# Logits of eight tiles in four column groups, shorter variances, and other orders in two routing stages

## The diff under test

- Statistics: the variance takes four VectorE operations in place of seven, 1/std and the new `shift` (minus mean times 1/std) five and a sum ahead, in place of five without it. Normalizing is x times 1/std plus `shift`.
- ScalarE normalizes groups of four tiles: 1, 2, 3 of eight in the first routing (none before), and all but group 6 in the second (0 to 3 before). The exponential's table is loaded early.
- Logits are made for eight tiles at once: four products (two halves of the features by two groups of tiles) go to four column groups 32 apart of one PSUM bank, one copy takes all, and a product with a 0/1 matrix `both` turns them back and adds the two halves.
- In the second routing the statistics come in three parts: batch three, and two quarters. The last heads' reciprocals go straight to eight lanes, TensorE spreads them with a 0/1 matrix, and VectorE divides from PSUM. The projection's pairs and the turns stand in another order.
- In the attention the division of the third batch's last part stands earlier in GpSimd's queue.

The core of the diff:

```diff
+        "both": kit.sb("both", [3 * APART + EXP, 2 * EXP]),
...
+    link(nc.gpsimd.memset(c["both"][:], 0.0))
+    for z in range(4):
+        a, to = z * APART, z // KD * EXP
+        link(nc.gpsimd.tensor_copy(c["both"][a:a + EXP, to:to + EXP], c["ident"][a:a + EXP, a:a + EXP]))
...
-def variance_of(nc, link, mean, stats, tmp, root_ready):
+def variance_of(nc, link, stats, tmp, root_ready):
+
 
     me, qe, mo, qo = stats[:, :, 1], stats[:, :, 2], stats[:, :, 4], stats[:, :, 5]
-    a, b, ve = tmp
-    link(nc.vector.tensor_tensor(mean, me, mo, ALU.add))
-    link(nc.vector.tensor_scalar(mean, mean, 0.5, None, ALU.mult))
+    a, b, ve, _ = tmp
     link(nc.vector.tensor_tensor(a, me, mo, ALU.subtract))
-    link(nc.vector.tensor_tensor(a, a, a, ALU.mult))
     link(nc.vector.tensor_tensor(b, qe, qo, ALU.add))
-    link(nc.vector.tensor_scalar(b, b, 1.0 / D, LN_EPS, ALU.mult, ALU.add))
-    nc.vector.scalar_tensor_tensor(ve, a, 0.25, b, ALU.mult, ALU.add).then_inc(root_ready, 1)
-
-
-def rstd_of(nc, link, rstd, tmp, act_ready, done=1):
-
-    a, b, ve = tmp
+    link(nc.vector.scalar_tensor_tensor(a, a, D / 4, a, ALU.mult, ALU.mult))
+    nc.vector.scalar_tensor_tensor(ve, a, D * LN_EPS, b, ALU.add, ALU.add).then_inc(root_ready, 1)
+
+
+def rstd_of(nc, link, stats, rstd, shift, tmp, act_ready, done):
+
+
+    a, b, ve, twice = tmp
+    link(nc.vector.tensor_tensor(twice, stats[:, :, 1], stats[:, :, 4], ALU.add))
     nc.vector.wait_ge(act_ready, done)
     link(nc.vector.reciprocal(a, rstd))
-    link(nc.vector.tensor_tensor(b, a, a, ALU.mult))
+    link(nc.vector.scalar_tensor_tensor(b, a, -0.5 / D, a, ALU.mult, ALU.mult))
     link(nc.vector.tensor_tensor(b, b, ve, ALU.mult))
-    link(nc.vector.tensor_scalar(b, b, -0.5, 1.5, ALU.mult, ALU.add))
-    link(nc.vector.tensor_tensor(rstd, a, b, ALU.mult))
+    link(nc.vector.scalar_tensor_tensor(rstd, b, 1.5, a, ALU.add, ALU.mult))
+    return nc.vector.scalar_tensor_tensor(shift, twice, -0.5, rstd, ALU.mult, ALU.mult)
...
-    HALVES = [slice(0, U), slice(U, NT)]
+    PARTS = [slice(0, U), slice(U, NT)] if r == 0 else [slice(0, U), slice(U, U + U // 2), slice(U + U // 2, NT)]
+    H = G // 2
...
+        BY_ACT = (1, 2, 3) if r == 0 else (0, 1, 2, 3, 4, 5, 7)
+        BY_DVE = [g for g in range(G) if g not in BY_ACT]
...
-                    sp.dma_start(inverses_of(tail["inv_dram"], last_heads), divisors[:]).then_inc(inv_out, 16)
-                    sp.wait_ge(inv_out, 16)
-                    for z in range(2):
-                        load_inverses(sp, tail["inv"][z], tail["inv_dram"], ALL_HALVES - 2 + z, KD - 1, o_in[z])
+                    sp.dma_start(by_head[:].rearrange("h (l c) -> h l c", c=PER_LANE),
+                                 divisors[:]).then_inc(heads_in, 16)
                     sp.wait_ge(averaged, 2)
...
-                        pool.wait_ge(o_in[z], 2 * 16)
-                        nc.gpsimd.tensor_tensor(tail["mean"][z][:, KD - 1, :], tail["mean"][z][:, KD - 1, :],
-                                                tail["inv"][z][:, KD - 1, :], ALU.mult).then_inc(averaged, 1)
+                    link(nc.gpsimd.memset(spreader[:], 1.0))
+                    link(nc.gpsimd.affine_select(out=spreader[:], in_=spreader[:], compare_op=ALU.is_ge, fill=0.0,
+                                                 base=0, pattern=[[1, P]], channel_multiplier=-HD))
+                    nc.gpsimd.affine_select(out=spreader[:], in_=spreader[:], compare_op=ALU.is_ge, fill=0.0,
+                                            base=HD - 1, pattern=[[-1, P]], channel_multiplier=HD).then_inc(spreader_made, 1)
...
+                def average(z):
+                    dve.wait_ge(spread, z + 1)
+                    dve.wait_ge(o_in[z], 16)
+                    of = tail["mean"][z][:, KD - 1, :]
+                    nc.vector.tensor_tensor(of, of, spread_ps[:, z, :], ALU.mult).then_inc(averaged, 1)
 
                 if tail:
...
+                    variances(0)
                     dve.wait_ge(sums_in, 16)
                     nc.vector.reciprocal(divisors[:], divisors[:]).then_inc(inverted, 1)
...
+                    deviations(0)
+                    nc.vector.memset(lgT_ps[:], 0.0).then_inc(blank, 1)
+                    add_pair(0)
+                    add_pair(1)
+                    pair_stats(0)
+                    average(0)
+                    average(1)
+                    pair_stats(1)
+                    add_pair(2)
+                    add_pair(3)
+                    pair_stats(2)
+                    pair_stats(3)
+                    dve.wait_ge(stats_done, 2 * PAIRS)
+                    variances(1)
+                    add_pair(4)
+                    deviations(1)
+                    dve.wait_ge(deviated, 2)
+                    add_pair(5)
+                    pair_stats(4)
+                    pair_stats(5)
+                    add_pair(6)
+                    pair_stats(6)
+                    add_pair(7)
+                    pair_stats(7)
                     dve.wait_ge(stats_done, NT - IN_ATTENTION)
...
+                    variances(2)
+                    deviations(2)
+                    dve.wait_ge(deviated, 3)
+                    normalize(6)
                 else:
...
+                    nc.vector.memset(lgT_ps[:], 0.0).then_inc(blank, 1)
+                    for part, tiles in enumerate(PARTS):
                         for t in range(NT)[tiles]:
                             if t % (NT // 4) == 0:
                                 dve.wait_ge(c["x_in"][t // (NT // 4)], 16)
                             tile_stats(nc, c, t).then_inc(stats_done, 1)
                         dve.wait_ge(stats_done, tiles.stop)
...
+                        variances(part)
+                        deviations(part)
+                        dve.wait_ge(deviated, part + 1)
+                        for g in BY_DVE:
+                            if tiles.start <= g * 4 < tiles.stop:
+                                normalize(g)
                 dve.wait_ge(c["made"], 1)
...
+                def taken(h):
+                    act.wait_ge(lgT_done, h + 1)
+                    if h >= 2:
+                        act.wait_ge(logits_done, h - 1)
+                    nc.scalar.copy(lgT[h % 2][:], lgT_ps[0:3 * APART + EXP, :]).then_inc(lgT_ready, 1)
...
+                def exp_table():
+                    nc.scalar.activation(warm[:], rstd[:, 0:1], ACT.Exp, scale=0.0)
...
                 roots(0)
+                act.wait_ge(deviated, 1)
                 if r == 0:
...
                     normalize(1)
                     turned(0)
                     normalize(2)
...
                     turned(1)
                     normalize(3)
+                    roots(1)
+                    taken(0)
+                    turned(2)
+                    turned(3)
+                    exp_table()
                     taken(1)
...
+                    turned(4)
+                    turned(5)
+                else:
+                    for g in range(G // CH):
+                        normalize(g)
                     roots(1)
...
+                    turned(0)
+                    act.wait_ge(deviated, 2)
+                    normalize(4)
+                    turned(1)
+                    normalize(5)
+                    roots(2)
+                    taken(0)
+                    turned(2)
+                    turned(3)
+                    act.wait_ge(deviated, 3)
+                    normalize(7)
+                    taken(1)
+                    exp_table()
+                    turned(4)
+                    turned(5)
+                taken(2)
+                exponentials(0)
+                turned(6)
+                turned(7)
+                taken(3)
+                exponentials(1)
+                for z in range(len(W_PARTS)):
+                    weights_high(z)
...
-                def logits(g):
-                    pe.wait_ge(xnT_ready, g + 1)
-                    if g:
-                        pe.wait_ge(lgT_ready, g)
-                    for k in range(KD):
-                        last = nc.tensor.matmul(lgT_ps[0:EXP, :], wg[:, k, :], xnT[g % 2][:, k, :], start=(k == 0), stop=(k == KD - 1))
+                def logits(h):
+                    pe.wait_ge(xnT_ready, 2 * h + 2)
+                    if h:
+                        pe.wait_ge(lgT_ready, h)
+                    else:
+                        pe.wait_ge(blank, 1)
+                    for z in range(4):
+                        last = nc.tensor.matmul(lgT_ps[z * APART:z * APART + EXP, :], wg[:, z % KD, :], xnT[z // KD][:, z % KD, :], start=True, stop=True)
                     last.then_inc(lgT_done, 1)
 
-                def turn_back(g):
-                    pe.wait_ge(lgT_ready, g + 1)
+                def turn_back(h):
+
+
+                    pe.wait_ge(lgT_ready, h + 1)
```

(113 more changed lines are left out.)

93 lines of the change are left out of this document (15 added, 78 removed).

## The computation

```python
def moe(x):                                   # E=8 experts, K=2 choices, capacity 1280
    probs = softmax(x @ Wg)
    top_vals, top_idx = top_k(probs, 2)
    loc = rank of each (choice, row) within its expert   # cumsum of the one-hot choices
    keep = loc < C
    gates = top_vals * keep / max(sum(top_vals * keep), 1e-9)
    hid = einsum('ech,ehf->ecf', rows of each expert, W_in); a, g = split(hid)
    out_e = einsum('ecf,efh->ech', gelu(a) * g, W_out)
    return sum over choices of out_e[expert, loc] * gates
x = x + 0.5 * moe(layernorm(x))
x = x + attention(layernorm(x))               # scores, tanh term, softmax, V, Wo
x = x + 0.5 * moe(layernorm(x))
```

## The kernel as it stood

| what | value |
|---|---|
| median of 3 runs | 1674.87 us (1668.58 to 1676.4) |
| profiled execution: own time, span | 1672.63 us, 1670.9 us |
| TensorE busy, share of the span | 1467.2 us, 88% |
| VectorE busy | 1029.0 us, 62% |
| ScalarE busy | 705.6 us, 42% |
| GpSimd busy | 678.5 us, 41% |
| mean granted TensorE clock | 0.932 |

### Profiler output for the unedited kernel

The page is one execution under the profiler, slowest core; times in us unless marked ns, Lnnn a source line. Parts: engine busy times, 40 slices in busy tenths (PEclk is TensorE's granted clock), DMA queues, the critical chain, the costliest instruction groups (busy, mean ns, idle before and its releaser), DMA issues. The chain is left out here.

```text
span 1670.9 us, 25093 instructions
## 1 busy us (share of the span) xinstructions
PE 1467.2 (88%) x8708; PEld 1083.9 (65%) x8708; DVE 1029.0 (62%) x2570; ACT 705.6 (42%) x1095; POOL 678.5 (41%) x633
## 2 busy tenths in 40 slices
PE   5399999999735799999999999999874999999994
PEld 2288888999634455555555555555533988888884
DVE  7655555555365677777777778875355656555651
ACT  3233333333222146666556656655542333333331
POOL 1155556654332443333333332234203455565533
PEclk9699999999957679999999999999985999999997
DMA  8344445443257936666567578452173344444425
GB/s 276 111 113 86 97 102 102 98 95 43 32 180 218 252 110 173 164 166 172 160 159 185 147 189 257 140 161 83 45 238 83 84 97 97 91 74 94 98 32 132
DMA packets 125838, 218.77 MB, mean 131 GB/s; under 512 B 20256, under 2 KB 86304, under 8 KB 122592
## 3 DMA queue, kind: packets, MB, share of 16 engines
q1 hardware_dynamic: 89104, 166.09, 34.2%
q0 software_dynamic: 30720, 42.62, 15.8%
q10 hardware_dynamic: 5904, 8.66, 1.8%
HBM read 131.08 MB, written 90.18 MB: 132 GB/s over the span
## 5 line engine op out<-in xcount | busy, mean ns | idle before, releaser
L1863 ACT ACTIVATE a_wts<-a_s_psum 128x1024 f32<-128x1024 f32 (+1 forms) x384 | 300.8, 809 | 183.7 <-PE a_s_psum L1980 181.7
L785 POOL DMA_INDIRECT sums<-e_res,e_sum_row x160 | 253.4, 1584 | 288.4 <-ACT e_res L906 262.8
L1739 DVE CUSTOM_DVE_ANT_0 a_m_psum<-a_m_psum,mask 128x128 f32<-128x128 f32 (+3 forms) x512 | 249.0, 502 | 131.5 <-PE a_m_psum L1955 123.7
L1955 PE MATMUL a_m_psum<-a_kp,a_qp 96*128 96x512 f32 (+2 forms) x768 | 289.4, 411 | 25.2 <-DVE a_parts L1739 9.8
L1955 PEld LDWEIGHTS a_m_psum<-a_kp,a_qp 96*128 96x128 f32 x768 | 149.4, 197 | 145.2 <-DVE a_parts L1739 61.5
L236 POOL DMA_INDIRECT e_slots<-normalized,e_token x160 | 164.8, 1030 | 181.5 <-DVE e_token L528 128.3
L894 ACT ACTIVATE e_act_a<-e_a_psum 128x512 f32<-128x512 f32 (+1 forms) x192 | 101.3, 528 | 277.6 <-PE e_a_psum L970 277.6
L1687 POOL TENSOR_SCALAR_AFFINE_SELECT a_wts<-a_wts 128x512 f32<-128x512 f32 x128 | 78.2, 634 | 337.5 <-ACT a_wts L1863 337.5
L1980 PE MATMUL a_s_psum<-a_qp,a_kp 97*128 97x512 f32 (+2 forms) x768 | 210.4, 356 | 0.4 <-ACT a_wts L1863 0.2
L828 DVE TENSOR_TENSOR e_hid<-e_act_a,e_g_psum 128x512 f32<-128x512 f32 (+1 forms) x192 | 114.5, 597 | 147.6 <-PE e_g_psum L970 146.9
L987 PE MATMUL e_o_psum<-e_w_hi,e_h_hi 128*128 128x256 f32 x640 | 183.3, 286 | 0.0
(11 more groups left out here) (258 smaller groups left out, 2559.4 us busy)
## 6 DMA issues: line engine op xcount, KB each, us to landing
packs<-x_res SPq DMA_DIRECT2D x48, 512.0 KB, 5.9
e_w_raw<-in_W_in SPq DMA_DIRECT2D x16, 1024.0 KB, 6.5
a_qp<-packs SPq DMA_DIRECT2D x16, 1024.0 KB, 7.6
a_kp<-packs SPq DMA_DIRECT2D x16, 1024.0 KB, 13.4
e_w_raw<-in_W_out SPq DMA_DIRECT2D x16, 512.0 KB, 8.5
normalized<-r_xn SPq DMA_DIRECT2D x16, 512.0 KB, 4.3
sums<-x_res SPq DMA_DIRECT2D x2, 4096.0 KB, 17.1
x_res<-sums SPq DMA_DIRECT2D x8, 1024.0 KB, 11.8
```

What stands on the lines that cost most here:

```text
L785: nc.gpsimd.indirect_dma_start(sum_dram, bass.IndirectOffsetOnAxis(ap=sum_row[:, at:at + 1], axis=0), res[j][:], None, bounds_check=last_r ...
L1739: nc.vector.tensor_tensor_reduce(products, products, c["mask"][:, QC - width:], 1.0, MASKED, ALU.add, ALU.max, top).then_inc(max_read, 1)
L1863: nc.scalar.activation(wts[(u * NS + s) % 2][:, j, 0:w], s_ps[q % 2][:, 0:w], ACT.Exp).then_inc(weighed, 1)
L1955: nc.tensor.matmul(m_ps[bank((n, h, z))][:, 0:stream], qp[n % NB][0:PACK, h, qt * P:(qt + 1) * P], kp[n % NB][0:PACK, h, part * QC:part * ...
```

## Expected

The prediction took the chain of VectorE, TensorE and ScalarE up to choose(1) to bound both routings. First routing 7.5 us plus second 9 us made 16.5 us off 1674.87, forecasting 1658.5 us, between 1650 and 1667.

## Timing with the edit

Faster: a run takes 1.0% less time than it did.

The kernel takes 1654.64 us (median of 4 runs, 1653.18 to 1655.12) where the kernel before took 1671.72 us in the runs beside it: ratio of the means 0.9896, 95% interval 0.9863 to 0.9929, 17.1 us less.

The account below looks back on a forecast made before the run.

Parts of the forecast that it names:

- The frame: Both routings: one chain of VectorE, TensorE and ScalarE up to choose(1); an earlier choose(1) shortens the span by as much.
- the four column groups matter less: Logits products of both routings: 15.1 us a routing; overlap gains over 1 us a round, counted only partly within 2.5 us.
- VectorE's relief: First routing: twelve of sixteen tiles normalized on ScalarE start second statistics 3.9 us earlier; shorter variances give 1 us.
- Rounds: First routing, second normalizing to choose(1): four rounds in place of eight and half the logits copies save about 2.5 us.
- The reciprocals: Second routing: GpSimd waits 12.89 us for spread reciprocals; avoiding the way through memory was counted within that routing's 9 us.
- The second routing's 9 us: No way through memory, batch three normalized during the last projection: choose(1) moves from 1244.95 to about 1236, 9 us.
- The strongest way to the other side: Second routing: ScalarE's 28 of 32 normalizings bound it, TensorE awaits reciprocals; savings lost, 1675 us; within 0.5% given 0.13.

Follow-up runs that it names:

- second traces of both kernels: The kernel before and the changed kernel each executed once more with nothing edited, for a second trace: 1668.63 us and 1649.05 us.

## Afterwards

### Why the sum of the prediction came out, and its parts did not

The measured outcome is 17.1 us less (1671.72 to 1654.64 us), where the prediction had 16.5 us, and its main cause is that the four logits products of eight tiles run beside one another in four column groups, in rounds whose pace, as read in the first routing, TensorE's own work sets. With these products made to run one after another, and all else of the change kept, the kernel took 1672.22 us, ratio 1.0007 (0.999 to 1.0025) to the kernel before; with the logits made group by group as before the change, and all else kept, 1669.62 us, ratio 0.9989 (0.9977 to 1.0). So the other parts of the change show next to no gain without the fast products, though with them they add to it.

- **The frame was right.** The prediction said that both routings are one chain up to choose(1), and that what comes earlier there shortens the span. choose(1) of the first routing came 8.2 us earlier, the first gather by the finished list also 8.2 us (74.29 to 66.11 us).
- **The step that failed: "the four column groups matter less".** The prediction saw that overlapping products would take over 1 us off a round, and counted it only in part, within 2.5 us for all that fewer rounds and copies bring to the first routing. But with the logits made as before and all else of the change kept, choose(1) of the first routing came at 45.58 us in place of 38.14: the logits part is worth 7.4 us there, of which up to some 2 us may be due to that run's order of ScalarE's copies. The reason is that inside the rounds TensorE hardly waits: before the change it was busy for all of 6.35 us in two rounds, after it for 7.49 of 8.17 us. A set of eight tiles took 1.05 us, against 3.70 us with the products one after another, and the sets came 4.1 us apart against 6.6: of 2.65 us a set, 2.5 us stand in the chain. The Trainium skill, "TensorE: Matmul & The Clock Gate", section "Why this matters for your kernels", says that products of few output columns, each in a column group of its own, run concurrently, and gives 2.38 times for three of them; this case's trace goes the same way: four of them ran 3.5 times faster (3.70 over 1.05).
- **VectorE's relief was sized about rightly and credited wrongly.** The prediction expected 3.9 us from moving twelve tiles to ScalarE and 1 us from shorter variances; VectorE's normalizing of the second half started 4.4 us earlier (29.15 to 24.80). The move gave the 3.9 us. The shorter variances gave 0.6 us in the first half, and in the second half the stretch from variance to normalizing grew by 0.2 us, since ScalarE's root stood behind a normalizing there and VectorE waited 1.02 us for it. With the old logits TensorE's rounds, 3.17 us a group, used the lead up: choose(1) at 45.58 us, 0.7 us before the 46.33 us of the kernel before. With the fast logits the move pays: with normalizing put back on VectorE choose(1) came at 41.47 us in place of 38.14, and the whole took 1656.80 us. So the two parts are no sum: the earlier start only pays because the rounds got faster, while the faster rounds keep most of the gain without the move.
- **Rounds.** 2.5 us were put down for fewer rounds and copies; from the normalizing of the second half to choose(1) the first routing lost 3.8 us (17.2 to 13.3). Fewer, larger rounds by themselves show no gain: with eight tiles a round but the products one after another choose(1) came at 48.29 us, 2.7 us later than with four tiles a round and all else of the change.
- **The reciprocals.** The prediction read a wait of 12.89 us of GpSimd as something that the second routing would get back. But TensorE had other pairs of the projection to do in that time: with the reciprocals through memory again the variance of the last tiles started 21.9 us after the second routing's start, with TensorE's spreading 22.3 us (in the trace where the pairs of that stretch ran at a granted clock of 1.00), and the whole took 1651.16 us. So this part of the change shows no gain.
- **The second routing's 9 us** were 4.9 us in the first pair of traces (48.2 to 43.3 us from the second routing's start to choose(1)) and 9.4 us in the second (47.8 to 38.3 us). The two traces of the changed kernel differ by a stretch of 7 us at a granted clock of 0.58 in place of 1.00. The fast logits are needed for these 9 us: with the logits as before and all else changed, the variance of the last tiles already came at 22.3 us, against 26.0 and 27.0 us before the change, yet choose(1) at 46.6 us. What brings that variance forward, batch three's own part or the order of the pairs, was not tried alone; it is not the reciprocals.
- **Between the routings** the first pair of traces shows 4.3 us less; the second traces of both kernels put 2 us on it. The same way varies by 5.4 us over all traces, so most of it is chance; stretches of it differ in granted clock, and what else varies was not looked for.
- **The strongest way to the other side** named ScalarE's 28 normalizings in the second routing as its bound, with TensorE standing before the third pair until the reciprocals land. That wait was 0.95 and 1.13 us in the two traces. Putting twelve normalizings back on VectorE left choose(1) at 39.4 us after the second routing's start, against 43.3 and 38.3 us with them on ScalarE: nothing like the loss of all that VectorE saves, which this way asked for, is seen. It does not show ScalarE free, as the run burdens VectorE with what it takes off ScalarE; in the first trace TensorE waited once for 2.02 us for a copy that stood behind a normalizing and the load of the exponential's table:

```profile
1218.99 1.56 PE L700 MATMUL r_lgT_psum<-r_xnT,wg 128*8 128x512 f32 x8 [2.02 <-ACT r_xnT L600]
```

That the sum (16.5 us) came so near to the measured 17.1 us is in part luck. In the first routing a relief that alone would bring 0.7 us and a logits part sized far too small add up to 7.5 us, where 8.2 us were measured; in the second, 9 us were built in part on reciprocals that show no gain. The time forecast, 1658.5 us, was taken off 1674.87 us, the median of three executions of the kernel before; with a fourth it is 1671.72 us.

### What to carry to other kernels

Where engines hand small pieces to each other in rounds, look at a window over a few rounds and find the engine that is busy for all of it. A cut in that engine's step shows almost in full in the distance between rounds, even if the step is a small share of the span: here 2.5 of 2.65 us. Work moved off another engine pays only until the next chain is the longest, so gains of two chains that meet are not added but compared. And products with few output columns are worth laying side by side in the array when they stand in such a round.

### What the runs showed of the hardware

- Four pairs of matmul records, each 128 rows by 8 columns with 512 elements moving, took 1.05 us in four column groups and 3.70 us when each filled all columns (eight columns of weights, zeros in the others).
- At the same place of the same kernel, with TensorE busy throughout, the granted clock was 0.58 in one execution and 1.00 in another; the same two pairs took 6.60 and 3.72 us, and the variance of the last tiles came 25.6 and 22.3 us after the second routing's start. In the first trace of the kernel before, two stretches after 560 us had 0.56 and 0.78. One trace of each kernel is too few to split 5 us among causes.
